# Global attention: order of maxima and scores on TensorE, subtractions in turn, sums copied by ScalarE

**Profile.** How to read it: one execution, slowest core, us unless ns; L and a number is a source line. 1 busy time by engine, 2 the same in 40 slices (tenths; PEclk the granted TensorE clock), 3 DMA queues, 4 the chain that set the end, 5 groups by cost and what they waited for, 6 DMA issues and landing times. The chain is left out here.

```text
span 6076.8 us, 139958 instructions
## 1 busy us (share of the span) xinstructions
PE 4761.3 (78%) x48479; PEld 3133.5 (52%) x48479; DVE 3648.3 (60%) x6013; ACT 3785.2 (62%) x5754; POOL 2498.1 (41%) x3013
## 2 busy tenths in 40 slices
PE   6568897997764647778954328999999999999997
PEld 3345565774432425556632215555555555555555
DVE  5458892211113547774432227888888888888883
ACT  4357783441113747776612208988998898889883
POOL 3312222220001422333313316666666666666664
PEclk8779998998677778889966659999999999999999
DMA  3444542113445335552233340010010101010105
GB/s 119 129 98 109 112 91 70 58 54 110 85 100 156 120 96 121 121 112 79 76 97 112 112 109 1 1 35 24 12 36 0 36 0 36 0 36 0 36 0 176
DMA packets 558298, 436.61 MB, mean 72 GB/s; under 512 B 222923, under 2 KB 538445, under 8 KB 545869
## 3 DMA queue, kind: packets, MB, share of 16 engines
q1 hardware_dynamic: 558029, 432.93, 27.5%
HBM read 273.11 MB, written 159.74 MB: 71 GB/s over the span
## 5 line engine op out<-in xcount | busy, mean ns | idle before, releaser
L587 POOL TENSOR_TENSOR ga_p_lo<-ga_p,ga_p_hi 128x512 f16<-128x512 f32 x1280 | 1572.2, 1242 | 841.9 <-ACT ga_p_hi L685 841.9
L704 DVE TENSOR_REDUCE ga_part_max<-ga_mx 128x1 f32<-128x1024 f32 x1045 | 1277.2, 1222 | 355.5 <-PE ga_mx L598 346.8
L684 ACT ACTIVATE ga_p<-ga_st 128x1024 f32<-128x1024 f32 x1025 | 1049.5, 1024 | 338.5 <-PE ga_st L616 277.6
L685 ACT ACTIVATE ga_p_hi<-ga_st 128x1024 f16<-128x1024 f32 x1025 | 1043.7, 1018 | 0.0
L635 PE MATMUL ga_o_ps<-ga_v,ga_p_hi 128*128 128x64 f16 x8192 | 860.9, 195 | 1.8 <-issue 1.8
L633 PE MATMUL ga_o_ps<-ga_v,ga_p_hi 128*128 128x65 f16 x8192 | 859.3, 193 | 1.7
L637 PE MATMUL ga_o_ps<-ga_v,ga_p_lo 128*128 128x65 f16 x8192 | 856.4, 192 | 3.1 <-issue 3.0
L633 PEld LDWEIGHTS ga_o_ps<-ga_v,ga_p_hi 128*128 128x128 f16 x8192 | 762.7, 96 | 146.6 <-issue 33.5
L635 PEld LDWEIGHTS ga_o_ps<-ga_v,ga_p_hi 128*128 128x128 f16 x8192 | 759.9, 97 | 116.8 <-issue 4.1
L614 PE MATMUL ga_st<-ga_q_hl,ga_k_hh 128*128 (+1 forms) x2054 | 782.0, 381 | 36.2 <-ACT ga_p_hi L685 21.0
L616 PE MATMUL ga_st<-ga_q_hm,ga_k_lc 128*128 (+1 forms) x2054 | 781.3, 380 | 0.0
(11 more groups left out here) (193 smaller groups left out, 8363.5 us busy)
## 6 DMA issues: line engine op xcount, KB each, us to landing
l_q<-qk_local SPq DMA_DIRECT2D x68, 512.0 KB, 7.5
l_k<-qk_local SPq DMA_DIRECT2D x136, 256.0 KB, 8.7
qk_local<-f_qks SPq DMA_DIRECT2D x256, 128.0 KB
v_local<-f_vs SPq DMA_DIRECT2D x32, 520.0 KB, 3.3
att_local<-l_o SPq DMA_DIRECT2D x32, 512.0 KB, 5.1
t_a<-att_local SPq DMA_DIRECT2D x32, 512.0 KB
x<-t_y SPq DMA_DIRECT2D x128, 128.0 KB
f_x<-x SPq DMA_DIRECT2D x32, 512.0 KB, 6.2
```

The source lines that it names most:

```text
L587: pool.tensor_tensor(p_lo[kp % RING][:, h, :], p32[kp % RING][:, h, :], p_hi[kp % RING][:, h, :], ALU.subtract).then_inc(low_pool, 1)
L684: act.activation(p32[kp % RING][:, :, :], st[kp % ST][:, :, :], ACT.Exp, scale=exp_scale)
L685: act.activation(p_hi[kp % RING][:, :, :], st[kp % ST][:, :, :], ACT.Exp, scale=exp_scale).then_inc(exp_done, 1)
L704: dve.tensor_reduce(part_max[:, k // KC, k % KC:k % KC + 1], mx[:, :, :].rearrange("p x n -> p (x n)"), AX.X, ALU.max).then_inc(mx_read, 1)
```

**Old kernel.**

- median of three runs: 6069.83 us (6068.69 to 6070.6)
- profiled execution, its span: 6078.71 us, 6076.8 us
- PE busy: 4761.3 us (78%)
- DVE busy: 3648.3 us (60%)
- ACT busy: 3785.2 us (62%)
- POOL busy: 2498.1 us (41%)
- 5000 to 5600 us: PE, DVE, ACT, POOL busy: 566.90, 507.18, 528.17, 410.76 us
- granted TensorE clock there: 1.00 of full speed

**Reference program.**

```python
xn = _group_norm(x, gn_scale, gn_bias)                   # x: 2 x 64 x 64 x 256
qkv = einsum('bhwc,cd->bhwd', xn, w_qkv).reshape(B, 4096, 4, 3 * 64)
q, k, v = split(qkv, 3, axis=-1)
atten = softmax(einsum('bihd,bjhd->bijh', q, k) * scale, axis=2)
res = einsum('bijh,bjhd->bihd', atten, v)
return einsum('bhwc,cd->bhwd', res.reshape(B, H, W, C), w_out) + b_out + xn
```

**Change tried.** TensorE issues half of the scores, one max matmul, the other half of the scores, the other max matmul; the reduction of the maxima is still one operation of 1,024 columns. GpSimd's and VectorE's subtractions wait for each other. ScalarE runs two steps ahead of the block's end, copies the sums out of PSUM once they are done, and has the table of the exponential loaded ahead of the loops. VectorE's copy into `q_hm` stands behind the reduction of the same step. The first maxima wait for three of the six loads, and the early maxima of the second block stand behind the first scores.

```diff
-                for dst, src in parts:
-                    sp.dma_start(dst, src).then_inc(head_loaded[u], 16)
+                for k, (dst, src) in enumerate(parts):
+                    done = first_loaded if n == 0 and k < FIRST else head_loaded[u]
+                    sp.dma_start(dst, src).then_inc(done, 16)
...
         @block.gpsimd
         def _(pool):
             pool.sem_inc(low_pool, LOW_START)
+            def low(j, kp):
+                pool.wait_ge(exp_done, j * KP + kp + 1 + ST)
+                pool.wait_ge(low_dve, j * D_LOWS + (lows(kp - 1)[0] if kp else 0) + LOW_START)
+                for h in by_pool(kp):
+                    pool.tensor_tensor(p_lo[kp % RING][:, h, :], p32[kp % RING][:, h, :],
+                                       p_hi[kp % RING][:, h, :], ALU.subtract).then_inc(low_pool, 1)
             for j in blocks_of(pool):
                 for kp in range(KP):
-                    pool.wait_ge(exp_done, j * KP + kp + 1 + ST)
-                    for h in by_pool(kp):
-                        pool.tensor_tensor(p_lo[kp % RING][:, h, :], p32[kp % RING][:, h, :],
-                                           p_hi[kp % RING][:, h, :], ALU.subtract).then_inc(low_pool, 1)
+                    low(j, kp)
+            low(HEADS * QB, 0)
         @block.tensor
         def _(pe):
-            def max_unit(base, k, u, q0):
+            def max_half(base, k, x, u, q0):
                 tq, c = k // KC, k % KC
-                if not (isinstance(base, int) and base + k < 1):
+                if x == 0 and not (isinstance(base, int) and base + k < 1):
                     pe.wait_ge(mx_read, base + k)
-                for x in range(2):
-                    last = pe.matmul(mx[:, x, :], q_hl[u][:, bass.ds(q0 + tq * P, P)],
-                                     k_hh[u][:, (2 * c + x) * 512:(2 * c + x + 1) * 512], start=True, stop=True)
-                last.then_inc(mx_ready, 1)
+                last = pe.matmul(mx[:, x, :], q_hl[u][:, bass.ds(q0 + tq * P, P)],
+                                 k_hh[u][:, (2 * c + x) * 512:(2 * c + x + 1) * 512], start=True, stop=True)
+                if x == 1:
+                    last.then_inc(mx_ready, 1)
             def max_rows(mj):
                 pe.wait_ge(cols_ready, mj + 1)
...
                                      start=(tq == 0), stop=(tq == QT - 1), skip_group_check=True)
                 last.then_inc(rows_ready, 1)
-            def scores(base, kp, u, q0):
-                pe.wait_ge(exp_done, base + kp + 1)
-                for h in range(2):
-                    keys = slice((2 * kp + h) * P, (2 * kp + h + 1) * P)
-                    pe.matmul(st[kp % ST][:, h, :], k_hh[u][:, keys], q_hl[u][:, bass.ds(q0, GT)],
-                              start=True, stop=False)
-                    last = pe.matmul(st[kp % ST][:, h, :], k_lc[u][:, keys], q_hm[u][:, bass.ds(q0, GT)],
-                                     start=False, stop=True)
-                last.then_inc(st_ready, 1)
+            def score_half(base, kp, h, u, q0):
+                if h == 0:
+                    pe.wait_ge(exp_done, base + kp + 1)
+                keys = slice((2 * kp + h) * P, (2 * kp + h + 1) * P)
+                pe.matmul(st[kp % ST][:, h, :], k_hh[u][:, keys], q_hl[u][:, bass.ds(q0, GT)],
+                          start=True, stop=False)
+                last = pe.matmul(st[kp % ST][:, h, :], k_lc[u][:, keys], q_hm[u][:, bass.ds(q0, GT)],
+                                 start=False, stop=True)
+                if h == 1:
+                    last.then_inc(st_ready, 1)
             def values(j, kp, u):
                 d, p = lows(kp)
...
                 if kp == 0:
-                    pe.wait_ge(block_out, j + FREE)
+                    pe.wait_ge(sums_out, j + FREE)
...
             def attend(j, u, qb, ahead):
                 for kp in range(KP):
+                    n, k = unit_of(kp)
                     if kp + AHEAD < KP:
-                        scores(j * KP, kp + AHEAD, u, qb * GT)
+                        next_scores = (j * KP, kp + AHEAD), (u, qb * GT)
                     else:
                         if kp + AHEAD == KP:
                             pe.wait_ge(q_ready, j + 2)
-                        scores((j + 1) * KP, kp + AHEAD - KP, *ahead[0])
-                    n, k = unit_of(kp)
-                    max_unit((j + n) * UNITS, k, *ahead[n - 1])
+                        next_scores = ((j + 1) * KP, kp + AHEAD - KP), ahead[0]
+                    for h in range(2):
+                        score_half(*next_scores[0], h, *next_scores[1])
+                        max_half((j + n) * UNITS, k, h, *ahead[n - 1])
                     values(j, kp, u)
                     if kp == ROW_STEP:
                         max_rows(j + 1)
             pe.wait_ge(consts, CONSTS)
-            pe.wait_ge(head_loaded[0], 16 * LOADS)
+            pe.wait_ge(first_loaded, 16 * FIRST)
             for k in range(UNITS):
-                max_unit(0, k, 0, 0)
+                for x in range(2):
+                    max_half(0, k, x, 0, 0)
             max_rows(0)
             pe.wait_ge(q_ready, 1)
+            pe.wait_ge(head_loaded[0], 16 * (LOADS - FIRST))
+            for kp in range(AHEAD):
+                for h in range(2):
+                    score_half(0, kp, h, 0, 0)
             for k in range(EARLY):
-                max_unit(UNITS, k, 0, GT)
-            for kp in range(AHEAD):
-                scores(0, kp, 0, 0)
+                for x in range(2):
+                    max_half(UNITS, k, x, 0, GT)
             with pe.Fori(0, HEADS // 2) as a:
                 for u in range(2):
                     first = a * (2 * QB) + u * QB
                     with pe.Fori(0, QB - 2) as qb:
                         attend(first + qb, u, qb, [(u, (qb + 1) * GT), (u, (qb + 2) * GT)])
-                    pe.wait_ge(head_loaded[1 - u], 16 * LOADS * (a + 1 + u))
+                    pe.wait_ge(head_loaded[1 - u], 16 * LOADS * (a + 1 + u) - (16 * FIRST if u else 0))
                     attend(first + QB - 2, u, QB - 2, [(u, (QB - 1) * GT), (1 - u, 0)])
                     attend(first + QB - 1, u, QB - 1, [(1 - u, 0), (1 - u, GT)])
...
             act.wait_ge(consts_in, 16)
             act.activation(id16[:, :], idf[:, :], ACT.Copy).then_inc(consts, 1)
+            act.preload_act_table(ACT.Exp)
+            act.sem_inc(sums_out, FREE)
             def exps(base, kp):
...
                 act.activation(p_hi[kp % RING][:, :, :], st[kp % ST][:, :, :], ACT.Exp,
                                scale=exp_scale).then_inc(exp_done, 1)
+            for kp in range(LEAD):
+                exps(0, kp)
             for j in blocks_of(act):
-                for kp in range(KP):
+                for kp in range(LEAD, KP + LEAD):
                     exps(j * KP, kp)
-            exps(HEADS * QB * KP, 0)
+                act.wait_ge(block_done, j + 1)
+                act.wait_ge(block_out, j + FREE)
+                act.activation(o_sum[:, :, :], o_ps[:, 0:QT * (hd + 1)].rearrange("p (t f) -> p t f", f=hd + 1),
+                               ACT.Copy).then_inc(sums_out, 1)
...
-            def low(base, kp):
+            def low(j, kp):
+                d, p = lows(kp)
                 for h in by_dve(kp):
-                    dve.wait_ge(exp_done, base + kp + 1 + ST)
+                    dve.wait_ge(exp_done, j * KP + kp + 1 + ST)
+                    dve.wait_ge(low_pool, j * P_LOWS + p + LOW_START)
                     dve.tensor_tensor(p_lo[kp % RING][:, h, :], p32[kp % RING][:, h, :], p_hi[kp % RING][:, h, :],
                                       ALU.subtract).then_inc(low_dve, 1)
             def attend(a, j, u, qb, u_next, q_next):
                 steps = Chain(dve, dve_steps, 2 + OWN * j)
                 for kp in range(KP):
+                    n, k = unit_of(kp)
                     if kp + 1 < KP:
-                        low(j * KP, kp + 1)
+                        low(j, kp + 1)
                     else:
-                        low((j + 1) * KP, 0)
+                        low(j + 1, 0)
+                    reduce_unit((j + n) * UNITS, k)
                     if kp == COPY_STEP:
                         rows_to_q(j + 1, u_next, q_next)
-                    n, k = unit_of(kp)
-                    reduce_unit((j + n) * UNITS, k)
                     if kp == COL_STEP:
                         max_to_cols(j + 1, steps)
-                dve.wait_ge(block_done, j + 1)
-                sums = o_ps[:, 0:QT * (hd + 1)].rearrange("p (t f) -> p t f", f=hd + 1)
-                steps.link(dve.reciprocal(rden[:, :], sums[:, :, hd]))
+                dve.wait_ge(sums_out, j + 1 + FREE)
+                steps.link(dve.reciprocal(rden[:, :], o_sum[:, :, hd]))
                 den = rden[:, :].rearrange("p (t o) -> p t o", o=1).broadcast_to([P, QT, hd])
                 dve.wait_ge(head_stored[u], 16 * a + FREE)
```

(7 more changed lines are left out.)

**Predicted.** The prediction took the loop through the one buffer of maxima, about 2.36 us per step, as the bound. Loop +123 us, ends of blocks +102 us and earlier start -10 us gave +215 us: 6,285 us, range 6,190 to 6,360.

**Effect.** New time over old: 1.0436, so slower.

The changed kernel takes 6339.88 us (median of 4 runs, 6336.63 to 6342.57) against 6069.26 us before: the ratio is 1.0436, 95% interval 1.0422 to 1.0449, 270.6 us more. The profiled execution has a span of 6334.7 us, 257.9 us more than before.

What follows compares the result with a forecast made beforehand.

Steps and rivals of the forecast that it cites:

- The loop: Global attention, one buffer of maxima: half the scores add 0.43 us, 1.93 becomes 2.36 us per step; +123 us.
- The ends of blocks: VectorE work not fitting between reductions lengthens each of 64 blocks by 1.6 us, net of today's loss; +102 us.
- The last operations of the maxima: VectorE at a block's end: last step of the maxima takes 1.10 us, estimated delay 0.5 to 1 us.
- The copy behind the reduction: VectorE's copy of rows, 0.70 us, stands behind a 1.22 us reduction while next scores wait: about 1 us per block.
- The division of the sums: Block's end: no delay priced; the sums on ScalarE were said to relieve engines that aren't in the loop.
- The subtractions taking turns: GpSimd and VectorE in global attention: turns, like table loads, relieve engines not in the loop; no gain counted.
- The earlier start: Start of the global attention: beginning earlier gives back perhaps 10 us.
- The rival named in the prediction: Global attention: subtractions no longer colliding remove most TensorE stalls; step about 2.16 us, kernel about 5,985 us; chance of faster 0.07.

**Why the prediction was right, and which of its terms were off.**

The prediction was 6,285 us (6,190 to 6,360) and slower; 6339.88 us was measured, slower and within the range. It summed +215 us where +270.6 us came.

**The main cause.** There is one buffer for the maxima, and TensorE and VectorE use it in turn: two max matmuls, then a reduction of 1,024 columns, and only then the next pair. The change put half of the scores, 0.43 us, between the two max matmuls, inside this loop, and left the reduction of 1.22 us whole. The loop grew from about 1.93 us, which was hidden in steps of 2.03 to 2.05 us, to 2.36 us, which nothing hides; it is repeated 1,024 times. With only this order put back, the changed kernel took 6079.43 us, 1.0007 of the kernel before; with only this order put into the kernel before it took 6307.63 us, 1.0381 of it. With the order kept and only half of the columns reduced (0.68 us) the changed kernel took 6005.36 us. So it is the order and the long reduction together.

The Trainium skill ("Perfetto Trace Analysis", section "Optimizing Scalar/DVE Operations") says that where an engine isn't saturated but causes bubbles on others, breaking up its instructions may let work finish sooner. The trace fits that case: VectorE was busy for 431.56 us of the 600 from 5000 us on, and TensorE waited for its reduction 308 times in 1,000 us. No run here splits the reduction in two; the nearest is the one that leaves half of it out.

**The loop, predicted 2.36 us.** Right for three steps of four; the fourth took 2.44 us, where the max matmul started 0.14 us after the end of the reduction instead of 0.06. The row of queries in the matmul's address changes every fourth unit. That this delays the matmul is read from the timeline; no run changes it. It happens with and without the turns. The mean was 2.378 us. Against the old average of 2.242 us this term is 1,024 x 0.136 = +139 us, where the prediction had +123.

**The ends of blocks, predicted at 1.6 us net of what blocks lost before, +102 us.** A block took 39.90 us, 1.85 more than 16 x 2.378, and 64 x 1.85 = +118 us. But this is not net. The old average of 2.242 us already held what blocks lost before, so the sum had no room to take it off again. Counted from the ordinary step of 2.03 us, a block lost 35.87 - 16 x 2.03 = 3.39 us before and loses 1.85 us now: net, the ends gave back 64 x 1.54 = 99 us, and the loop alone cost 1,024 x (2.378 - 2.03) = 356 us. Part of the 99 us comes with the longer steps: with only the order put into the kernel before, a block lost about 1.3 us. The 1.6 us was also near for the wrong reasons, since an overpriced part and a forgotten one made up for each other, which is luck:

- The last operations of the maxima, put at 0.5 to 1 us, cost 0.09 us (a step of 2.47, where the kernel before took 3.29). The prediction priced the last of them at the 1.10 us that it took before. That was mostly a wait, behind a subtraction of GpSimd: in the changed kernel the same instruction took 0.18 us.
- The copy behind the reduction, put at about 1 us, cost 1.31 us (a step of 3.69 us; 2.78 before), since the next scores wait for it: 1.5 us at most, 36.4 us in 25 waits. With the copy put back ahead of the reduction that step took 2.81 us and the kernel 6284.17 us, 55.7 us less.
- The division of the sums, counted as nothing because ScalarE isn't in this loop, cost 0.53 us (a step of 2.91 us; 3.21 before): VectorE is in the loop, and its chain from the sums stands between two reductions.

**"The subtractions taking turns relieve engines that aren't in this loop."** Right for GpSimd, wrong for VectorE, which is in the loop. Collisions went (its subtraction from 779 to 687 ns), and in the changed kernel this bought nothing. The waits aren't free: without them the changed kernel took 6317.37 us, 22.5 us less. About 6 us of these are seen at the division of the sums, where VectorE's subtraction no longer stands 0.29 us; the rest stays open.

**The earlier start, predicted at 10 us.** It gave about 6 us. The first max matmul came 2.3 us earlier in the span, but the stage before had ended 4.0 us later there. Counted from VectorE's last instruction of that stage, it came 69.8 us later (3541.7 to 3611.5) instead of 76.1 us (3537.7 to 3613.8).

The rival named in the prediction, that the collisions were what held TensorE and that the kernel would fall to about 5,985 us, did not come true: with the order put back and the turns kept, the kernel was level with the one before. Its ordinary steps took 1.97 to 2.03 us, hardly less than the 2.03 us of the kernel before. In each block the step with the last operations of the maxima fell from 3.29 to 2.47 us, and the step with the copy behind the reduction rose from 2.78 to 3.69 us. That these two offset each other is read from the timelines; a kernel with both the old order and the old place of the copy wasn't tried.

**What to carry to other kernels.**

Where two engines hand one buffer back and forth, add up the round: the producer's instructions from first to last, the consumer's, and the gaps (here 1.04, 0.04, 1.22 and 0.06 us, 2.36 us in all). Anything that is interleaved into the producer's part is paid in every round as soon as the round is longer than the step was without it. Interleaving could pay if the consumer starts on the first part while the second is made, or if there is a second buffer; no run here tried either. Take an instruction's price from a stretch where it didn't wait: a mean of 1,100 ns for four columns is a wait, not work. And count what is new and what is lost today from the same base, the average step or the ordinary one.

**What the runs showed of the hardware.**

The operation on four columns that takes two tensors from SBUF (the last one of the maxima) took 1.10 us in the kernel before, and 0.18 us in the changed one. In the kernel before it began at 5021.65, 0.09 us after a subtraction of GpSimd that ended at 5022.72, and ended right behind that, at 5022.75:

```profile
5021.56 1.16 POOL L587 TENSOR_TENSOR ga_p_lo<-ga_p,ga_p_hi 128x512 f16<-128x512 f32 x1 [0.57 <-ACT ga_p_hi L685]
```

In the changed kernel it began at 5013.50, and GpSimd had been idle since 5012.43 and started again at 5014.46. In the changed kernel without the turns it began at 5006.23, 0.13 us ahead of GpSimd's subtraction: it took 0.18 us, and GpSimd's 1.69 us instead of 1.16. With only the order put into the kernel before, the same: 0.18 and 1.69 us. So the one that started second paid. The reductions of 1,024 columns, which read PSUM, took 1,221 to 1,224 ns on average in all of these kernels, whatever GpSimd did. The Trainium skill ("SBUF — State Buffer", section "Who interferes with whom") states that a VectorE instruction with two SBUF inputs contends with a GpSimd instruction that reads SBUF, that the one issued second is blocked, and that a reduction doesn't contend on this chip. The traces agree, with the numbers above.

In the changed kernel with only half of the columns reduced, another small operation, a multiplication of four columns by a constant with one input in SBUF, took 668 ns on average instead of 177:

```profile
L737 DVE TENSOR_SCALAR ga_max_cols<-ga_neg_max 128x4 f16<-128x4 f32 x29 | 19.4, 668 | 1.0
```

In the block that was looked at it ran from 5009.01 to 5009.71 us, and GpSimd's subtractions ended at 5009.68: it ended right behind them. The same section of the Trainium skill ("SBUF — State Buffer", "Who interferes with whom") counts multiplications by a constant among the operations that can run in a mode that uses both ports, and can then contend with GpSimd even with one input. The 668 ns agree; that this one ran in such a mode no trace here shows. What was 0.18 us in one kernel became 0.67 us when its neighbours moved.
